# A decoder layer's softplus as a product of squared terms, and copies and sums of squares moved to ScalarE

## The chip, the cores and the metric

The kernel runs on one core of one Trainium2 chip. The metric is the time of one execution in device microseconds; a lower number is better. Engines are called as the profile calls them: PE (TensorE; PEld is its weight load), DVE (VectorE), ACT (ScalarE), POOL (GpSimd) and SP (SyncE, which issues most DMAs).

## The reference

One decoder layer on a batch of 4 rows of 512 tokens of width 512, in float32: an attention of 16 small heads with one shared key and value, a selective state-space mixer on a second input, a grouped-query attention with a mixture of 8 experts (two per token), each followed by a sum and a norm. The parts that the change touches:

```python
# mixer, per row: x is the convolved and silu'd input (512 channels x 512 steps)
dt = jax.nn.softplus(dt_low @ dt_proj_w + dt_proj_b)
def step(state, inp):                    # 16 states per channel
    d, b, c, u = inp
    dA = jnp.exp(d[..., None] * A)
    state = state * dA + (d * u)[..., None] * b[:, None, :]
    return state, jnp.einsum('bdn,bn->bd', state, c)
# second attention: 16 query heads, 4 key heads of 128
q = rmsnorm(q, q_norm_w)
k = rmsnorm(k, k_norm_w)
q, k = apply_rope(q), apply_rope(k)
attn = softmax(causal(q @ k.T / sqrt(128))) @ v
```

## The kernel before

Each engine has its own program, written out by hand, and engines meet at semaphores only. `go` is an ACTIVATE on ACT; `tt`, `ts` and `stt` are two-input, scalar and scalar-then-two-input operations of DVE or POOL; `wait` and `wait1` hold the engine until a count is reached; `x.by(ins)` lets an instruction raise signal `x`. Every engine runs its own list in order, so that whatever it waits for holds up all that is written behind.

**Mixer.** 512 inner channels are 4 blocks `c` of 128 partitions, with 16 states `n` each: 64 slots `i = 16 c + n` per row. A slot is an exponential `dA` on ACT (`decay`, L832, two slots ahead), on DVE `dBu = du * B` (L1112) and the scan over 512 steps (L1117), on POOL `hc = st * C` (L1432), and on PE an identity matmul that adds `hc` into the output bank (`add`, L494). The rows of B and C for a slot come by a DMA on SP into `bcr`, a ring of 3, each issued once `hc` of three slots earlier is done. `dtv` is the step size, `du` first the argument of softplus and then dt times the input `uc`.

**Softplus** of block c + 1 is made while block c's slots run: with x the argument, DVE makes |x| at n = 0 (`absolute`, L1091), ACT exp(-|x|) at n = 1 (`fall`, L824), DVE at n = 3 z = e / (e + 2) (`argument`: L1096, a reciprocal L1097, L1098), and POOL from n = 3 to 13 a series of 14 operations of 128x512 (`chain`, L1404 to L1419): the square of z, a polynomial of degree 5 in it, times z, plus max(x, 0), and `du` as the product with `uc`. Slot 0 of a block waits for this `du` on DVE and ACT. Block 0's chain has no slots to lie between: it runs in one piece, in row 0 ahead of the first attention, in later rows on POOL after the first queries of the second attention.

**Where slots run.** All 64 slots of row 0 lie in row 0's own first attention, two to each of 32 units (one unit is two of its 16 heads for one tile of 128 queries). For rows 1 to 3, 44 of the 64 lie in the second attention of the row before: two per head from head 2 on (`head_slot`) and four between key groups (`gap_slot`), and the other 20 in the row's own first attention. So the program is: prologue, first attention of row 0 (105 to 372 us of the profile), then three times second attention with slots (409 to 764, 933 to 1289, 1463 to 1817) and first attention, a last second attention without slots (1985 to 2285), and the experts (to 2812).

**Second attention.** Four key groups of four heads. For a head, PE makes scores in four tiles of up to 512 columns, DVE their maxima, ACT the exps with their sums (`exps2`, L957, tiles 3 and 2 then 1 and 0), PE turns the exps (L451) into banks 4 and 5. Three copies bring them to SBUF: ACT 128x512 (L986), DVE 128x512 (L1295, signal `pt2v_out`) and ACT 128x256 (L992); PE then multiplies with the values (L699). ACT's slots stand before the first copy and before the last. The norm of queries and keys goes from PSUM through a Square on ACT (L923, L948) and a `reduce_sum` per head on DVE (L1222, L1239, signals `ksum`, `qsum`) to an inverse root on POOL; DVE rotates the same tile.

Of the kernel before, what the change touches and what calls it, by code (L numbers as in the profile page):

```python
# [19 lines left out]
def fitted_atanh(degree):  # L20

    points = np.cos(np.pi * (np.arange(40) + 0.5) / 40)
    w = (points + 1.0) / 18.0
    z = np.sqrt(w)
    line = np.polynomial.chebyshev.Chebyshev.fit(w, 2.0 * np.arctanh(z) / z, degree, domain=[0.0, 1.0 / 9.0])
    return line.convert(kind=np.polynomial.Polynomial, domain=[-1, 1], window=[-1, 1]).coef
# [36 lines left out]
SERIES = [float(x) for x in fitted_atanh(5)[::-1]]  # L63
CHAIN = 13
# [56 lines left out]
def build(nc, a, out):  # L121
# [3 lines left out]
    with sems, ctx:  # L125
# [41 lines left out]
        minus_half = rb("minus_half", [P, 4])  # L167
# [27 lines left out]
        zb, z2b = rb("zb", [P, T]), rb("z2b", [P, T])  # L195
# [36 lines left out]
        gs1, gsm, gs2 = signal("g_step1", 3 * NT), signal("g_stepm", NC * CHAIN), signal("g_step2", 2 * NT + KV * NT)  # L232
# [17 lines left out]
        xc_ok, abs_ok, z_ok = signal("xc_ok", NC), signal("abs_ok", NC), signal("z_ok", NC)  # L250
# [12 lines left out]
        ksum, k2_rot, qsum, q2_rot = signal("ksum", NT), signal("k2_rot", NT), signal("qsum", KV * NT), signal("q2_rot", KV * NT)  # L263
# [28 lines left out]
        def counted(engine, b):  # L292
# [9 lines left out]
            (a_neg, a["alog"].rearrange("(c p) n -> p c n", p=P)), (dskip, a["dskip"]),  # L302
# [494 lines left out]
        def _(act):  # L797
            go = nc.scalar.activation

            def mixer(wait, wait1):  # L800
# [24 lines left out]

                def decay(i):
                    c, n = divmod(i, NS)
                    if n == 0:
                        wait1(dug_ok, c + 1)
                    if i >= AHEAD:  # L830
                        wait1(scan_ok, i - AHEAD + 1)
                    dA_ok.by(go(dA[:, i % AHEAD, :], dtv[:, c % 2, :], ACT.Exp, scale=a_neg[:, c, n:n + 1]))  # L832

                def slot(i):
# [71 lines left out]
            def second_attention(wait, wait1, r, ahead):  # L906
                pad, silu, x_dbl, delta, fall, slot = mixer(wait, wait1)
# [30 lines left out]
                for c in range(KV):  # L938
                    first, last_head = G2 * c, G2 * c + G2 - 1

                    def queries(c, t):
                        n = NT * c + t
                        wait(q2_ps, n + 1)
                        if n >= 2:
                            wait(qsum, n - 1)
                        else:
                            wait(ksum, NT)
                        qsq.by(go(sqj[:, n % 2, :], ps[:, t, :], ACT.Square))  # L948
# [18 lines left out]
                    if c == 0:  # L967
# [61 lines left out]
            pad, silu, x_dbl, delta, fall, slot = mixer(wait, wait1)  # L1029
# [9 lines left out]
            fall(0)  # L1039
            first_attention(wait, wait1, 0, lambda u: unit_steps(u, False), slot)  # L1040
# [19 lines left out]
        def _(v):  # L1060
# [9 lines left out]
            def mixer(wait, wait1, r):  # L1070
# [34 lines left out]
                def slot(i):  # L1105
# [15 lines left out]
                    if n == 3 and c + 1 < NC:  # L1121
                        argument(c + 1)
# [3 lines left out]
                return taps, absolute, argument, finish, slot  # L1126
# [78 lines left out]
            def second_attention(wait, wait1, r, ahead):  # L1205
                step = stepper(vs2, wait)
                taps, absolute, argument, finish, slot = mixer(wait, wait1, r + 1)
# [24 lines left out]
                def rotate_query(c, t):  # L1232
# [6 lines left out]
                    qsum.by(nc.vector.reduce_sum(ssq[:, t, :], sqj[:, (NT * c + t) % 2, :].rearrange("p (h d) -> p h d", h=4), AX.X))  # L1239
# [8 lines left out]
                for c in range(KV):  # L1248
# [30 lines left out]
                    if c == 0 and ahead:  # L1279
                        argument(0)  # L1280
                    for h in range(first, last_head + 1):
                        if h < last_head:
# [3 lines left out]
                            minus2(h + 1)  # L1286
                        if ahead:
# [77 lines left out]
            taps, absolute, argument, finish, slot = mixer(wait, wait1, 0)  # L1365
# [3 lines left out]
            argument(0)  # L1369
            first_attention(wait, wait1, 0, lambda u: unit_steps(u, False), slot, finish)  # L1370
            assert vs1.n == V_STEPS1 and vsm.n == V_STEPSM, (vs1.n, vsm.n)
            with v.Fori(0, B - 1) as b:
# [3 lines left out]
                taps, absolute, argument, finish, slot = mixer(wait, wait1, b + 1)  # L1376
# [7 lines left out]
        def _(pool):  # L1384
# [9 lines left out]
            def mixer(wait1, r):  # L1394

                def chain(c, k):

                    z, z2, q = zb[:], z2b[:], dtv[:, c % 2, :]

                    if k == 0:  # L1400
                        wait1(z_ok, c + 1)
                        if c >= 2:
                            wait1(dA_ok, NS * (c - 1))
                        gsm.by(tt(z2, z, z, ALU.mult))  # L1404
                    elif k == 1:
                        gsm.by(ts(q, z2, SERIES[0], SERIES[1], ALU.mult, ALU.add))
                    elif k < 10:
                        if k % 2 == 0:
                            gsm.by(tt(q, q, z2, ALU.mult))
                        else:  # L1410
                            gsm.by(ts(q, q, SERIES[(k + 1) // 2], None, ALU.add))
                    elif k == 10:
                        gsm.by(tt(q, q, z, ALU.mult))
                    elif k == 11:
                        gsm.by(ts(z2, du[:, c, :], 0.0, None, ALU.max))
                    elif k == 12:
                        gsm.by(tt(q, q, z2, ALU.add))
# [20 lines left out]
                return chain, slot  # L1438
# [16 lines left out]
            def second_attention(wait, wait1, r, ahead):  # L1455
                chain, slot = mixer(wait1, r + 1)
# [4 lines left out]
                for t in range(NT):  # L1461
                    wait(ksum, t + 1)
                    rms_root(ssq[:, t, :], rms[:, t, :], D2, krms)

                def queries(c, t):
# [4 lines left out]
                    wait(qsum, NT * c + t + 1)  # L1470
# [4 lines left out]
                if ahead:  # L1475
# [444 lines left out]
```

How the kernel before makes its waits and increments, by code:

```python
            def wait(s, k):  # L275
                value = base[s.per] + k if k else base[s.per]
                if not (isinstance(value, int) and value <= 0):
                    engine.wait_ge(s.handle, value)
# [1 line left out]
            def wait1(s, k):  # L280
                value = base[s.per] + (s.per + k)
                if not (isinstance(value, int) and value <= 0):
                    engine.wait_ge(s.handle, value)
# [38 lines left out]
        @block.sync  # L322
# [22 lines left out]
                def states():  # L345
                    wait1(xdbl_out, 1)
                    sp.dma_start(bc_dram[r1].rearrange("n (s t) -> (n s) t", s=2), xdbl[RK:XR, :]).then_inc(bc_stored, 16)
                    sp.wait_ge(bc_stored, r1 * 16 + 16)
                    for i in range(RING):
                        rows_of(i)
# [58 lines left out]
                    for u in range(UNITS):  # L410
                        for i in unit_steps(u, now):
                            slot(i)
            for s in (stored, *moe.values()):
                sp.sem_inc(s, 1)
            for dst, src in CONST:
                sp.dma_start(dst[:], src).then_inc(loaded, 16)
            sp.dma_start(cT, a["cT"][0].rearrange("(k p) t -> p k t", p=P)).then_inc(cT_in, 16)
            sp.dma_start(xT[:], a["xT"][0].rearrange("(k p) t -> p k t", p=P)).then_inc(xT_in, 16)
            sp.wait_ge(zero_ok, 1)
            sp.dma_start(slot_dram.rearrange("(n p) d -> p n d", p=P), wide(x1[:, 0:1, :], 1, BLOCKS)).then_inc(zero_ok, 16)
            chunk(1, wo1)
            sp.wait_ge(folded, FOLDS)
```

## Time and profile before

| | |
|---|---|
| time, median of 3 runs | 2809.64 us (2808.6 to 2817.9) |
| the profiled execution | 2814.49 us, span 2812.6 |
| busy share of the span | PE 80%, DVE 57%, ACT 34%, POOL 33% |
| mean granted clock of PE | 0.905 |

The profile's rows follow below in numbered groups. In a row of a timeline the first number is the start in us and the second the duration; a name in the brackets at its end is what the engine waited for. In a row of groups, the count is how many instructions of one line and shape there are over the whole kernel; behind the first bar are the busy time in us and the mean in ns, behind the second the engine's idle time just before them, with what ended most of it.

### The profile page before, as it was taken

To read this page: it belongs to the slowest core of one execution; us is meant where nothing else is said; L and a number is where in the kernel's file an instruction comes from. 1 tells how busy PE (TensorE), PEld (TensorE's weight loads), DVE (VectorE), ACT (ScalarE), POOL (GpSimd) and SP (SyncE) were. 2 spreads that over 40 slices of the span, in tenths; PEclk is the share of its full clock that TensorE was granted. 3 is DMA by queue.
4 is the path that set the end of the run, shared out by engine and by line. 5 is a ranking of instruction groups with operands and counts; after the bars stand their busy time and mean duration, and the time that the engine had idled before them with its cause. 6 is when DMAs were issued, how large, how long until landed. Compare 5 with 4: busy or idle time off the path is not lost. (4 is left out here: it accounts for less than half of the span.)

```text
span 2812.6 us, 31833 instructions
## 1 busy us (share of the span) xinstructions
PE 2246.1 (80%) x8079; PEld 1162.3 (41%) x8080; DVE 1592.5 (57%) x2487; ACT 954.8 (34%) x2343; POOL 925.0 (33%) x854
## 2 busy tenths in 40 slices
PE   2676779889898889889978889998899834888870
PEld 0232234444444444445434444443455522445440
DVE  3298875778667667774865777667544420111116
ACT  1243323333455243333723333455233311222210
POOL 0377732536512155544223536512200022000006
PEclk8677689999989989998999999989999967999995
DMA  7133411233332113333212233331100046411127
GB/s 272 73 131 123 146 60 69 83 112 135 116 125 77 69 53 113 112 124 138 99 39 69 83 112 135 124 118 69 59 31 30 1 169 227 144 58 54 52 65 223
DMA packets 109567, 287.74 MB, mean 102 GB/s; under 512 B 14016, under 2 KB 15552, under 8 KB 107216
## 3 DMA queue, kind: packets, MB, share of 16 engines
q1 hardware_dynamic: 104272, 269.00, 27.5%
q0 software_dynamic: 5120, 16.78, 1.8%
q8 instruction: 65, 1.06, 0.2%
q14 instruction: 110, 0.90, 0.1%
HBM read 242.86 MB, written 42.88 MB: 102 GB/s over the span
## 5 line engine op out<-in xcount | busy, mean ns | idle before, releaser
L1432 POOL TENSOR_TENSOR hc<-st,bcr 128x512 f32<-128x512 f32 x256 | 349.7, 1366 | 675.1 <-DVE st L1117 528.0
L1117 DVE TENSOR_TENSOR_SCAN st<-dA,dBu 128x512 f32<-128x512 f32 x256 | 374.2, 1462 | 30.3 <-DVE dBu L1112 0.4
L494 PE MATMUL ps<-hc,ident 128*128 128x512 f32 x512 | 309.7, 699 | 101.5 <-POOL hc L1432 77.1
L456 PE MATMUL ps<-wring,xT 128*128 128x512 f32 x768 | 344.1, 598 | 2.0 <-ACT xT L912 2.0
L456 PE MATMUL ps<-wring,attnT 128*128 128x512 f32 x640 | 281.6, 596 | 10.0 <-DVE attnT L1140 6.3
L1112 DVE TENSOR_TENSOR dBu<-du,bcr 128x512 f32<-128x512 f32 x256 | 214.2, 837 | 59.4 <-POOL du L1419 37.7
L832 ACT ACTIVATE dA<-dtv,a_neg 128x512 f32<-128x512 f32 x256 | 182.5, 720 | 155.6 <-POOL du L1419 95.0
L1785 DVE TENSOR_TENSOR hmid<-gact,ps 128x352 f32<-128x352 f32 x39 | 20.3, 522 | 378.0 <-ACT gact L1713 318.9
L451 PE MATMUL ps<-ident,prob 128*128 128x128 f32 x1280 | 202.1, 287 | 33.4 <-ACT turned L986 28.2
L456 PEld LDWEIGHTS ps<-wring,xT 128*128 128x128 f32 x768 | 144.6, 192 | 182.4 <-issue 179.6
L676 PE MATMUL ps<-kv,qT 128*128 128x512 f32 (+3 forms) x512 | 183.3, 479 | 35.0 <-ACT prob L957 33.5
L451 PEld LDWEIGHTS ps<-ident,prob 128*128 128x128 f32 x1280 | 159.1, 149 | 120.7 <-issue 69.9
L1658 PE MATMUL ps<-wgu,xT 128*128 x624 | 192.9, 462 | 5.7 <-POOLq L1833 2.9
L456 PEld LDWEIGHTS ps<-wring,attnT 128*128 128x128 f32 x640 | 122.1, 192 | 165.8 <-issue 162.6
L1253 DVE TENSOR_REDUCE mx<-ps 128x1 f32<-128x512 f32 (+3 forms) x256 | 114.8, 485 | 99.4 <-PE ps L677 97.3
L541 PE MATMUL ps<-kv,qT 32*128 32x384 f32 (+3 forms) x512 | 122.9, 553 | 60.2 <-ACT prob L871 58.5
L1843 POOL DMA_INDIRECT tok<-y_scratch,place_u x32 | 35.2, 1099 | 401.7 <-DMA y_scratch<-yo 393.7
L1390 POOL TENSOR_SCALAR rms<-ssq 128x4 f32<-128x4 f32 (+1 forms) x96 | 23.3, 243 | 436.1 <-DVE ssq L1239 247.3
L494 PEld LDWEIGHTS ps<-hc,ident 128*128 128x128 f32 x512 | 91.8, 212 | 172.2 <-POOL hc L1432 106.8
L957 ACT ACTIVATE prob<-ps,nmx,rms 128x512 f32<-128x512 f32 (+3 forms) x256 | 155.4, 619 | 11.5 <-DVE nmx L1258 11.3
L699 PE MATMUL ps<-turned,kv 128*128 128x512 f32 (+3 forms) x512 | 153.6, 444 | 0.6
L1658 PEld LDWEIGHTS ps<-wgu,xT 128*128 128x128 f32 x624 | 118.8, 191 | 84.1 <-issue 26.7
(192 smaller groups left out, 3431.1 us busy)
## 6 DMA issues: line engine op xcount, KB each, us to landing
bcr<-bc_scratch SPq DMA_DIRECT2D x256, 512.0 KB, 3.6
wring<-in_qw SPq DMA_DIRECT2D x16, 1024.0 KB, 5.1
wring<-in_ow SPq DMA_DIRECT2D x16, 1024.0 KB, 6.1
wgu<-in_wgu SPq DMA_DIRECT2D x8, 1408.0 KB, 6.7
slot_scratch<-x SPq DMA_DIRECT2D x1, 9984.0 KB, 32.3
xin<-slot_scratch SPq DMA_DIRECT2D x39, 256.0 KB, 2.6
y_scratch<-yo SPq DMA_DIRECT2D x39, 256.0 KB, 2.0
wring<-in_kvw SPq DMA_DIRECT2D x8, 1024.0 KB, 8.5
```

The source lines that it names most:

```text
L451: return nc.tensor.transpose(dst, src, ident[:])
L456: last = mm(dst, lhs(k), rhs(k), start=(k == 0), stop=(k == n - 1))
L494: ya_ps.by(mm(ps[:, 7, :], ident[:], hc[:, i % RING, :], start=(n == 0), stop=(n == NS - 1)))
L541: mm(ps[:, bank + e, 0:n], qT[g:g + 32, hg, i * P:(i + 1) * P], k1T[g:g + 32, 0:n], start=True, stop=False)
L676: mm(ps[:, i, 0:n], qT[:, h % G2, i * P:(i + 1) * P], k2T[:, c, 0:n], start=True, stop=False)
L699: last = mm(ps[:, 6, j * P:T], v2[:, j, c * D2:(c + 1) * D2], probT2[:, h % 2, at:at + T - j * P], start=(j == 0), stop=(j == NT - 1))
L832: dA_ok.by(go(dA[:, i % AHEAD, :], dtv[:, c % 2, :], ACT.Exp, scale=a_neg[:, c, n:n + 1]))
L957: p2_exp.by(go(prob[:, h % 2, STARTS[i]:STARTS[i] + n], ps[:, i, 0:n], ACT.Exp, bias=nmx[:, h % 2, i:i + 1], scale=rms[:, i, h % G2:h % G2 ...
L1112: dbu_ok.by(tt(dBu[:, i % 2, :], du[:, c, :], bcr[:, i % RING, 0, :], ALU.mult))
L1117: scan_ok.by(nc.vector.tensor_tensor_scan(st[:, i % RING, :], dA[:, i % AHEAD, :], dBu[:, i % 2, :], 0.0, ALU.mult, ALU.add))
L1432: hc_ok.by(tt(hc[:, i % RING, :], st[:, i % RING, :], bcr[:, i % RING, 1, :], ALU.mult))
L1658: last = mm(ps[:, 2 + 2 * half + s, 0:I], xT[:, s, k, :], wgu[:, bass.ds(e, 1), k, half * I:(half + 1) * I].rearrange("p o i -> p (o i)"), ...
```

## The change

- **Softplus.** log(1 + e) with e = exp(-|x|) is now e times a polynomial of degree 8 in e, written as four factors (s e + b)^2 + d. ACT makes each square with one ACTIVATE (`factor`, scale s, bias b from the constant `shift`) into a buffer of two, DVE adds d and multiplies on (`fold`), then adds max(x, 0) and makes `du` (`inputs`). In a block, factors stand at slots n = 2 to 5, folds at 3 to 6, `inputs` at 7. Reciprocal, `argument` and POOL's `chain` are gone; POOL keeps `hc` and the roots.
- **Block 0** in the row loop: ACT has factors 0 and 1 behind `fall(0)`, 2 and 3 behind the first exps; DVE folds 0 and 1 behind the first maxima, 2, 3 and `inputs` behind those of head 1.
- **The copy** `pt2v_out` of each head goes from DVE to ACT, ahead of the 128x256 copy.
- **Sums of squares** of queries and keys: four ACTIVATEs of 128 columns with a running sum instead of one of 512 and DVE's `reduce_sum`.

```diff
 # ACT, mixer
+def factor(c, k):
+    wait1(e_ok, c + 1)
+    if NF * c + k >= 2:
+        wait1(fold_ok, NF * c + k - 1)
+    factor_ok.by(go(fb[:, k % 2, :], zb[:], ACT.Square, scale=STRETCH, bias=shift[:, k:k + 1]))
 ...
-if i % NS == 1 and i // NS + 1 < NC:
-    fall(i // NS + 1)
+c, n = divmod(i, NS)
+if c + 1 < NC:
+    if n == 1:
+        fall(c + 1)
+    if 2 <= n < 2 + NF:
+        factor(c + 1, n - 2)
 # ACT, queries of the second attention (the keys alike)
-qsq.by(go(sqj[:, n % 2, :], ps[:, t, :], ACT.Square))
+for g in range(G2):
+    ins = go(sqj[:, n % 2, g * D2:(g + 1) * D2], ps[:, t, g * D2:(g + 1) * D2], ACT.Square,
+             accum_out=ssq[:, t, g:g + 1])
+qsq.by(ins)
 # DVE, mixer
-def argument(c):
-    wait1(e_ok, c + 1)
-    step(ts(z2b[:], zb[:], 2.0, None, ALU.add))
-    step(nc.vector.reciprocal(z2b[:], z2b[:]))
-    z_ok.by(tt(zb[:], z2b[:], zb[:], ALU.mult))
+def fold(c, k):
+    q = dtv[:, c % 2, :]
+    wait1(factor_ok, NF * c + k + 1)
 ...
+    fold_ok.by(stt(q, fb[:, k % 2, :], FACTORS[k][1], q if k else zb[:], ALU.add, ALU.mult))
+
+def inputs(c):
+    q = dtv[:, c % 2, :]
+    wait1(fold_ok, NF * (c + 1))
+    step(stt(q, du[:, c, :], 0.0, q, ALU.max, ALU.add))
+    dug_ok.by(tt(du[:, c, :], q, uc[:, c, :], ALU.mult))
 ...
-if n == 3 and c + 1 < NC:
-    argument(c + 1)
+if c + 1 < NC:
+    if 3 <= n < 3 + NF:
+        fold(c + 1, n - 3)
+    if n == 3 + NF:
+        inputs(c + 1)
 # DVE, second attention
-qsum.by(nc.vector.reduce_sum(ssq[:, t, :], sqj[:, (NT * c + t) % 2, :].rearrange("p (h d) -> p h d", h=4), AX.X))
 ...
-wait(pt2_ps, 3 * h + 2)
-if h >= 2:
-    wait(o2_ps, h - 1)
-pt2v_out.by(copy(probT2[:, h % 2, T:2 * T], ps[:, 5, :]))
 # ACT, second attention, per head, behind slot(head_slot(h, 1))
+wait(pt2_ps, 3 * h + 2)
+pt2v_out.by(go(probT2[:, h % 2, T:2 * T], ps[:, 5, :], ACT.Copy))
 # POOL: chain() and its places are removed
-if c + 1 < NC:
-    for k in range(CHAIN + 1):
-        if chain_slot(k) == n:
-            chain(c + 1, k)
```

DVE, slots 2 to 4 of row 0's first attention, before. L1112 is `dBu`, L1117 the scan, L1096 to L1098 the argument, L1134 and L1135 a unit's maxima:

```order
L1112 TENSOR_TENSOR dBu<-du,bcr 128x512
L1117 SCALAR_TENSOR_TENSOR st<-dA,dBu 128x512
L1112 TENSOR_TENSOR dBu<-du,bcr 128x512
L1117 SCALAR_TENSOR_TENSOR st<-dA,dBu 128x512
L1096 TENSOR_SCALAR z2b<-zb 128x512
L1097 RECIPROCAL z2b<-z2b 128x512
L1098 TENSOR_TENSOR zb<-z2b,zb 128x512
L1134 TENSOR_REDUCE mx<-ps 128x2
L1135 TENSOR_SCALAR nmx1b<-mx 128x2
L1112 TENSOR_TENSOR dBu<-du,bcr 128x512
L1117 SCALAR_TENSOR_TENSOR st<-dA,dBu 128x512
```

The same place after (`dBu` is now L1142, the scan L1147, the maxima L1167 and L1168, a fold L1122):

```order
L1142 TENSOR_TENSOR dBu<-du,bcr 128x512
L1147 SCALAR_TENSOR_TENSOR st<-dA,dBu 128x512
L1142 TENSOR_TENSOR dBu<-du,bcr 128x512
L1147 SCALAR_TENSOR_TENSOR st<-dA,dBu 128x512
L1122 SCALAR_TENSOR_TENSOR dtv<-fb,zb 128x512
L1167 TENSOR_REDUCE mx<-ps 128x2
L1168 TENSOR_SCALAR nmx1b<-mx 128x2
L1142 TENSOR_TENSOR dBu<-du,bcr 128x512
L1147 SCALAR_TENSOR_TENSOR st<-dA,dBu 128x512
L1122 SCALAR_TENSOR_TENSOR dtv<-fb,dtv 128x512
L1142 TENSOR_TENSOR dBu<-du,bcr 128x512
L1147 SCALAR_TENSOR_TENSOR st<-dA,dBu 128x512
```

The three operations in one place have become one fold behind each of four slots.

POOL in the same stretch of row 0, before: block 1's chain (L1404 to L1411) stands between `hc` (L1432):

```order
L1419 TENSOR_TENSOR du<-dtv,uc 128x512
L1432 TENSOR_TENSOR hc<-st,bcr 128x512 x4
L1404 TENSOR_TENSOR z2b<-zb 128x512
L1406 TENSOR_SCALAR dtv<-z2b 128x512
L1432 TENSOR_TENSOR hc<-st,bcr 128x512
L1409 TENSOR_TENSOR dtv<-dtv,z2b 128x512
L1411 TENSOR_SCALAR dtv<-dtv 128x512
L1432 TENSOR_TENSOR hc<-st,bcr 128x512
```

After, POOL's list for the whole of row 0's mixer and the roots (L1424, L1426) behind it:

```order
L1438 TENSOR_TENSOR hc<-st,bcr 128x512 x64
L1424 TENSOR_SCALAR rstd<-mv 128x1
L1426 TENSOR_TENSOR rstd<-rstd,minus_half 128x1
L1424 TENSOR_SCALAR rstd<-mv 128x1
L1426 TENSOR_TENSOR rstd<-rstd,minus_half 128x1
```

All 64 `hc` now follow one another with nothing between.

ACT in a head of the last row's second attention, before: the first copy (L986), exps (L957), the second copy (L992), the sums (L965):

```order
L986 ACTIVATE turned<-ps 128x512
L957 ACTIVATE prob,den<-ps,nmx,rms 128x512
L957 ACTIVATE prob,den<-ps,nmx,rms 128x384
L992 ACTIVATE turned<-ps 128x256
L957 ACTIVATE prob,den<-ps,nmx,rms 128x256
L957 ACTIVATE prob,den<-ps,nmx,rms 128x128
L965 ACTIVATE turned<-ps 128x512
```

After, with the first copy at L1003, exps at L969, the second copy at L1011 and the sums at L977:

```order
L1003 ACTIVATE turned<-ps 128x512
L969 ACTIVATE prob,den<-ps,nmx,rms 128x512
L969 ACTIVATE prob,den<-ps,nmx,rms 128x384
L1009 ACTIVATE turned<-ps 128x512
L1011 ACTIVATE turned<-ps 128x256
L969 ACTIVATE prob,den<-ps,nmx,rms 128x256
L969 ACTIVATE prob,den<-ps,nmx,rms 128x128
L977 ACTIVATE turned<-ps 128x512
```

The copy that came from DVE (L1009) stands between the two pairs of exps; in rows with a mixer, the second slot of the head stands just ahead of it.

## Rows read from the trace of the kernel before

**Rows 1.** Windows of row 0's first channel and of row 1: span; PE, PEld, DVE, ACT, POOL; clock.

```profile
128.00:192.00 64.00, 43.53 (x142) 18.90 (x142) 57.38 (x54) 30.52 (x66) 48.85 (x30) 0.71 0.33 116
...
545.00:625.00 80.00, 69.91 (x240) 36.64 (x238) 58.91 (x85) 28.14 (x65) 32.31 (x28) 0.96 0.35 118
```

**Rows 2.** Timeline of DVE in row 0: start, us, operation, [idle before and its releaser].

```profile
127.79 0.69 DVE L1112 TENSOR_TENSOR dBu<-du,bcr 128x512 f32<-128x512 f32 x1 [17.12 <-POOL du L1419]
...
134.77 0.68 DVE L1112 TENSOR_TENSOR dBu<-du,bcr 128x512 f32<-128x512 f32 x1
...
321.82 0.68 DVE L1112 TENSOR_TENSOR dBu<-du,bcr 128x512 f32<-128x512 f32 x1
...
370.61 1.50 DVE L1158 COPY rope<-rden1b 128x512 f32<-128x512 f32 x1
```

**Rows 3.** Timeline of all engines in one unit of row 0's channel 3.

```profile
341.73 0.68 DVE L1112 TENSOR_TENSOR dBu<-du,bcr 128x512 f32<-128x512 f32 x1
...
341.85 0.37 ACT L871 ACTIVATE prob<-ps,nmx1b 128x128 f32<-128x128 f32 x1 [0.43 <-DVE nmx1b L1135]
...
342.20 0.36 ACT L871 ACTIVATE prob<-ps,nmx1b 128x128 f32<-128x128 f32 x1
...
342.49 1.23 DVE L1117 TENSOR_TENSOR_SCAN st<-dA,dBu 128x512 f32<-128x512 f32 x1
...
343.85 1.57 POOL L1432 TENSOR_TENSOR hc<-st,bcr 128x512 f32<-128x512 f32 x1 [2.06 <-DVE st L1117]
...
344.39 2.12 DVE L1117 TENSOR_TENSOR_SCAN st<-dA,dBu 128x512 f32<-128x512 f32 x1
...
347.85 0.68 DVE L1112 TENSOR_TENSOR dBu<-du,bcr 128x512 f32<-128x512 f32 x1
```

**Rows 4.** Groups by line and form, DVE: busy, mean ns | idle before, releaser.

```profile
L1097 DVE RECIPROCAL z2b<-z2b 128x512 f32<-128x512 f32 x16 | 53.7, 3353 | 0.6
...
L1091 DVE SCALAR_TENSOR_TENSOR zb<-du 128x512 f32<-128x512 f32 x16 | 10.8, 673 | 43.5 <-ACT du L820 43.1
```

**Rows 5.** PE's waits in row 1's second attention, 470 to 764: us, times, longest.

```profile
PE ps L494 <- POOL hc L1432: 10.4, 7, 2.8
PE ps L451 <- ACT turned L986: 8.5, 3, 5.9
PE ps L676 <- ACT prob L957: 8.1, 6, 1.6
PE ps L494 <- DVE uc L1103: 5.6, 2, 4.6
```

**Rows 6.** Timeline of ACT and PE in row 1's second attention.

```profile
497.89 1.95 ACT L832 ACTIVATE dA<-dtv,a_neg 128x512 f32<-128x512 f32 x3 [5.83 <-POOL du L1419]
...
576.21 2.32 PE L699 MATMUL ps<-turned,kv 128*128 128x512 f32 x8
...
583.28 4.11 PE L699 MATMUL ps<-turned,kv 128*128 128x512 f32 x8
```

**Rows 7.** Groups by line and form, second attention and PE's turns, whole kernel.

```profile
L1295 DVE COPY turned<-ps 128x512 f32<-128x512 f32 x64 | 42.3, 661 | 1.1 <-PE ps L451 1.1
...
L986 ACT ACTIVATE turned<-ps 128x512 f32<-128x512 f32 x64 | 37.8, 590 | 33.0 <-PE ps L451 32.7
...
L992 ACT ACTIVATE turned<-ps 128x256 f32<-128x256 f32 x64 | 24.4, 382 | 47.6 <-PE ps L451 47.2
...
L948 ACT ACTIVATE sqj<-ps 128x512 f32<-128x512 f32 x64 | 38.2, 596 | 205.5 <-PE ps L456 205.5
...
L957 ACT ACTIVATE prob<-ps,nmx,rms 128x128 f32<-128x128 f32 x64 | 29.8, 465 | 0.0
...
L957 ACT ACTIVATION_READ_ACCUMULATOR prob<-ps,nmx,rms 128x1 f32 x256 | 53.1, 207 | 0.0
...
L451 PE MATMUL ps<-ident,prob 128*128 128x128 f32 x1280 | 202.1, 287 | 33.4 <-ACT turned L986 28.2 <-ACT turned L880 4.1 <-ACT prob L888 1.0
...
L451 PE MATMUL ps<-ident,rden 128*128 128x128 f32 x256 | 41.3, 286 | 9.8 <-DVE turned L1295 9.5
```

More of the change, by code:

```diff
@@ L17, with fitted_log1p @@
 AX = mybir.AxisListType
[L20 to L26, printed above, removed]
+def fitted_log1p(degree):
+    e = (np.cos(np.pi * (np.arange(400) + 0.5) / 400) + 1.0) / 2.0
+    y = np.log1p(e) / e
+    line = np.polynomial.chebyshev.Chebyshev.fit(e, y, degree, domain=[0.0, 1.0], w=1.0 / y)
+    coef = line.convert(kind=np.polynomial.Polynomial, domain=[-1, 1], window=[-1, 1]).coef
+    roots = [z for z in np.polynomial.polynomial.polyroots(coef) if z.imag > 0]
+    assert len(roots) == degree // 2 and coef[-1] > 0
+    s = float(coef[-1]) ** (1.0 / degree)
+    return s, [(-s * z.real, (s * z.imag) ** 2) for z in roots]
 P = 128
@@ L61 @@
 FOLDS = 4 * ND
-SERIES = [float(x) for x in fitted_atanh(5)[::-1]]
-CHAIN = 13
+STRETCH, FACTORS = fitted_log1p(8)
+NF = len(FACTORS)
 UNITS = 2 * H1
@@ L906, in second_attention @@
             def second_attention(wait, wait1, r, ahead):
-                pad, silu, x_dbl, delta, fall, slot = mixer(wait, wait1)
+                pad, silu, x_dbl, delta, fall, factor, slot = mixer(wait, wait1)
                 def hidden_out(t):
@@ L921, in second_attention @@
                     if t >= 2:
-                        wait(ksum, t - 1)
-                    ksq.by(go(sqj[:, t % 2, :], ps[:, KBANKS[t], :], ACT.Square))
+                        wait(ksq, t - 1)
+                    for g in range(KV):
+                        ins = go(sqj[:, t % 2, g * D2:(g + 1) * D2], ps[:, KBANKS[t], g * D2:(g + 1) * D2], ACT.Square,
+                                 accum_out=ssq[:, t, g:g + 1])
+                    ksq.by(ins)
                     if t + 2 < NT:
@@ L977, in second_attention @@
                     exps2(first, [3, 2, 1, 0])
+                    if c == 0 and ahead:
+                        factor(0, 2)
+                        factor(0, 3)
                     for h in range(first, last_head + 1):
@@ L1028, in _ @@
             wait, wait1 = waits(act, fixed(-1))
-            pad, silu, x_dbl, delta, fall, slot = mixer(wait, wait1)
+            pad, silu, x_dbl, delta, fall, factor, slot = mixer(wait, wait1)
             for c in range(NC):
@@ L1039, in _ @@
             fall(0)
+            for k in range(NF):
+                factor(0, k)
             first_attention(wait, wait1, 0, lambda u: unit_steps(u, False), slot)
@@ L1206, in second_attention @@
                 step = stepper(vs2, wait)
-                taps, absolute, argument, finish, slot = mixer(wait, wait1, r + 1)
+                taps, absolute, fold, inputs, finish, slot = mixer(wait, wait1, r + 1)
                 def rotate(src, t, cos, sin):
@@ L1286, in second_attention @@
                             minus2(h + 1)
+                        if ahead and h == 0:
+                            fold(0, 2)
+                            fold(0, 3)
+                            inputs(0)
                         if ahead:
@@ L1364, in _ @@
             wait, wait1 = waits(v, fixed(-1))
-            taps, absolute, argument, finish, slot = mixer(wait, wait1, 0)
+            taps, absolute, fold, inputs, finish, slot = mixer(wait, wait1, 0)
             for c in range(NC):
@@ L1368, in _ @@
             absolute(0)
-            argument(0)
+            for k in range(NF):
+                fold(0, k)
+            inputs(0)
             first_attention(wait, wait1, 0, lambda u: unit_steps(u, False), slot, finish)
@@ L1375, in _ @@
                 second_attention(wait, wait1, b, True)
-                taps, absolute, argument, finish, slot = mixer(wait, wait1, b + 1)
+                taps, absolute, fold, inputs, finish, slot = mixer(wait, wait1, b + 1)
                 first_attention(wait, wait1, b + 1, lambda u: unit_steps(u, True), slot, finish)
@@ L1455, in second_attention @@
             def second_attention(wait, wait1, r, ahead):
-                chain, slot = mixer(wait1, r + 1)
+                slot = mixer(wait1, r + 1)
                 def rms_root(src, dst, width, ok, scale=1.0):
@@ L1474, in second_attention @@
                     queries(0, t)
-                if ahead:
-                    for k in range(CHAIN + 1):
-                        chain(0, k)
                 for c in range(KV):
@@ L1497, in _ @@
             wait, wait1 = waits(pool, fixed(-1))
-            chain, slot = mixer(wait1, 0)
-            for k in range(CHAIN + 1):
-                chain(0, k)
+            slot = mixer(wait1, 0)
             first_attention(wait1, lambda u: unit_steps(u, False), slot)
```

74 lines of the change are left out of this document (26 added, 48 removed).

## The prediction

> **What bounds the kernel now.** I read the windows by stage first, since the kernel is a string of stages with different limits. In row 0's first attention the busy digits already tell it [rows 1]: from 128 to 192 us DVE is busy 57.38 of 64 us and POOL 48.85, PE 43.53 at a granted clock of 0.71. In the second attention of a later row (545 to 625) PE has 69.91 of 80 us, DVE 58.91, ACT 28.14. So row 0's mixer is bound by DVE, with POOL in its way; rows 1 to 3 are bound by PE, which loses time to waits; ACT has room in both.
>
> Then I read DVE's timeline at the start of row 0's slots [rows 2]. Slot 0's `dBu` starts at 127.79 after 17.12 us in which DVE waited for `du` from POOL's series. From there to the first slot of channel 3 (321.82) are three channels: 194.0 / 3 = 64.7 us for 16 slots each, or 8 units of two slots.
>
> Third, how one unit runs with no series on POOL [rows 3]. Channel 3 has no next channel to prepare. Two `dBu` that stand a unit apart start at 341.73 and 347.85: 6.12 us. The scan at 342.49 took 1.23 us with POOL idle; that at 344.39, with POOL's `hc` (343.85, 1.57 us) beside it, took 2.12. DVE and POOL thus hold each other up where both read SBUF, and POOL's work is paid for by DVE too. A wide unit of channel 0 (127.79 to 134.77) took 6.98 us [rows 2], of which about 0.6 is the absolute value of the next channel, so 6.38.
>
> Last, PE's waits in row 1's second attention [rows 5], all that lies between a PE-bound stage and its end: 10.4 us for `hc`, 8.5 for ACT's turned copy (5.9 of it at once), 8.1 for the exps, 5.6 for the convolution's output `uc`. Over the whole kernel PE waited 28.2 us for that turned copy [rows 7], about three times the 8.5, so the three rows are alike.
>
> **Row 0: the start.** The series of channel 0 goes from POOL. Before, DVE's reciprocal (3.35 us, [rows 4]) and two short steps come ahead of POOL's 14 operations. After, four factors (ACT) and four folds (DVE) overlap in a chain of two buffers, so the chain costs about four folds and two operations for `inputs`. A fold is a two-input operation on 128x512 that the trace doesn't have; nearest is the absolute value (L1091), 0.67 us. Six of those are 4.0 us, about what the reciprocal and its neighbours took, so DVE reaches slot 0 when it now begins to wait, and the 17.1 us go.
>
> **Row 0: three channels.** A channel after is 8 units of 6.12 to 6.38, plus the next channel's absolute value 0.67, four folds 2.7, `inputs` 1.4, the previous channel's end (a fold's kind, 0.7), and the normaliser's spread, 1.5 (370.61, [rows 2]) with 0.2 for small steps: 56.1 to 58.2, and I take 57.7. That is 7.0 less than 64.7, and 21 for the three channels that prepare one. Together 38. PE's 43.5 us [rows 1] would fill 75% of such a channel and more in the wide units, so not all arrives: I take 33. Bounds: if each fold and `inputs` step is stretched by POOL as the scan is (2.12 / 1.23, so 0.67 becomes 1.16), the channel is 61.2 and three save 10, less about 3 for PE: 24 with the start. With the short unit and no loss on PE it is 43.
>
> **Rows 1 to 3, second attention.** Here `du` of channel 0 comes late: ACT's first `dA` of the row waits 5.83 us for it (497.89, [rows 6]); behind that `dA` in ACT's queue stands the turned copy, and PE waits for that copy. With the series on ACT and DVE, spread over slots, this goes: of 8.5 I take 7.7. PE's 10.4 for `hc` come while POOL does pieces of the series between two `hc`; POOL then has nothing else in a slot, so I take 8.4. Of the wait for `uc` 1.5, as DVE loses the reciprocal (one lump of 3.35 us in its queue, ahead of a max, a scan or `uc`); of that for exps 1.2, as their maxima stand in the same queue; and 0.7 of the copy (L1295) moved from DVE. After such a stall PE runs slow: eight `values` matmuls took 2.32 us at 576.21 and 4.11 at 583.28, right after a stall [rows 6]. Two such places a row make 3.5. Sum 23.
>
> Given back: ACT gets, per row, 16 factors, 16 copies and longer sums of squares. The copy costs 0.66 us on DVE, and its twin on ACT (L986) 0.59 [rows 7]. It is put ahead of the second turned copy (L992), where ACT idled 47.6 us in 64 heads waiting for PE, 0.74 a head, so that wait hides it; without this cover it is 0.59 a head and late for the next head's exps. The factor is an ACTIVATE of that same size, 0.6, in a head in which ACT has room. The query squares were one ACTIVATE of 0.60 for 512 columns (L948); now four of 128 columns. Such a pair of ACTIVATE and accumulator read can follow one another in 0.35 us (341.85 to 342.20, [rows 3]) and at most costs 0.47 + 0.21 [rows 7], so 1.4 to 2.7, and I take 1.5, near the pipelined row; DVE's `reduce_sum` of about that extra goes, on the same path to the root. I take 2.5 back for ACT at heads with both a copy and a factor and 0.5 for the first queries: 3. Net 20 a row, 60 for three. Bounds: 12 (17 of the stalls, 5 back) to 27 (nothing back, and the clock one time more).
>
> **The rest.** First attentions of rows 1 to 3 are full of PE work and keep the folds and factors they already had room for: 1 each, 3. The last row has no mixer; PE waits 9.5 us in all for the copy on DVE (L451, [rows 7]), most of it there: I take 2.5 saved, 0.5 lost in the queries, so 2; 0 to 8 for the two together. The loaded constant and experts: nothing.
>
> **Sum.** 33 + 60 + 5 = 98. The profiled execution took 2814.5 us (span 2812.6), the median of three runs is 2809.6, and they reach from 2808.6 to 2817.9; I subtract from the middle of the two, 2812: **2714**. Its own range is 132 to 60 off: 2680 to 2752.
>
> **Rivals.** *B, only row 0 and the late `du`.* PE's waits for `hc` and exps may come from the lock between DVE and POOL over `hc` itself, which stays, not from the series. For it: `hc` alone slows a scan [rows 3]. Against: POOL has half as much to do. Then 33 + 3 x 7 = 54: 2758. *C, the clock follows.* With stalls gone PE might stay at full clock in more places (0.71 in row 0, 0.96 in the row loop, [rows 1]). Row 0 43, 27 a row, first attentions 9, last row 5: 138, so 2674. Against: in row 0 PE idles in each unit however short. *E, nothing.* 16 folds a row beside `hc` cost 1.16 each and take the place of the reciprocals, and PE's waits only change name; within 0.3%, about what a measurement of this kernel can tell from no change. Against: the 17 us at the start don't depend on it.
>
> *D, slower: ACT becomes the bound in the second attention.* The moved copy and the factor stand in ACT's queue ahead of exps [1, 0] of the next head. If neither is covered, a head is late by 0.59 for the copy, 0.6 for the factor and 0.74 when the copy's wait comes instead of beside: 1.95, say 2.0. PE's next scores wait for these exps. Over 64 heads that is 128 against the 98: 2812 + 30 = 2842. It turns slower from 98 / 64 = 1.5 us a head. For it: PE already waits 8.1 a row for exps [rows 5]. Against: ACT is busy 28 of 80 us.
>
> A rule speaks for D: the Trainium skill, "ScalarE: Activation LUTs", section "Rules for kernel authors", has simple arithmetic such as add and multiply on VectorE rather than ScalarE, which per element is up to about 3x slower in bf16. By it the moved copy and the squares would be the wrong way round, and by its factor (an estimate) the copy would be up to 2.0 us on ACT. The trace doesn't agree for these f32 copies out of PSUM: 661 ns on DVE, 590 on ACT [rows 7].
>
> **Chances.** A 0.62, B 0.18, C 0.12, E 0.03, D 0.05. ACT's idle share is why D has no more, and the 17 us with a known cause why E has so little. The range goes from 2678 (C's nearer half left out) to 2764 (B in). Faster 0.92 (A, B, C), same 0.03, slower 0.05.
>
> **What would show it.** Right: DVE's first `dBu` starts at about 111 us; row 0's channels stand 57 to 58 us apart; ACT's first `dA` in a second attention doesn't wait for `du`; PE's waits for L986's copy and `hc` are a few us a row; POOL shows only `hc` and roots. Wrong: PE's waits for exps or for the moved copy grow to ten and more a row (D); scans of 2.1 us in all slots and PE still waiting 10 us for `hc` (B); folds of over 1.2 us. If row 0's channels stay above 61 us, the lock between DVE and POOL, not the series, set them.

## The result and the profile after

The changed kernel takes 2713.3 us (median of four runs, 2709.1 to 2716.3), the kernel before 2813.4 (four runs, 2808.6 to 2817.9): a ratio of 0.9647, 95% interval 0.9628 to 0.9666. The forecast was 2714 in 2678 to 2764. The sum came out; its parts did not, as the stages show. Their borders are read from DVE's timeline (the first key rotation of a second attention, and DVE's last instruction as the end), in one profiled execution of each kernel, so that their sum can differ by some us from the difference of the medians:

| stage | before, us | after, us | change | forecast |
|---|---|---|---|---|
| to the end of row 0's mixer and first attention | 410.4 | 362.4 | -47.9 | -33 |
| row loop, first pass | 524.6 | 508.9 | -15.7 | -21 |
| second pass | 529.4 | 508.5 | -20.9 | -21 |
| third pass | 524.5 | 507.8 | -16.6 | -21 |
| last second attention and experts | 818.8 | 821.9 | +3.1 | -2 |

The windows of the changed kernel, for row 0's first three channels and for the heads of row 1's second attention, from PE's first scores to its last product with the values (span; PE, PEld, DVE, ACT, POOL with counts; granted clock, DMA share, GB/s):

```profile
109.00:164.30 55.30, 47.04 (x166) 20.95 (x166) 53.47 (x58) 33.88 (x71) 23.63 (x16) 0.80 0.41 143
164.30:221.00 56.70, 40.19 (x161) 16.66 (x160) 54.56 (x60) 30.22 (x70) 22.76 (x16) 0.93 0.44 149
221.00:276.40 55.40, 42.18 (x138) 16.85 (x136) 53.62 (x61) 27.81 (x68) 23.35 (x16) 0.77 0.43 152
...
421.70:676.50 254.80, 233.37 (x864) 127.43 (x864) 177.75 (x280) 127.03 (x362) 74.20 (x64) 0.98 0.31 110
```

The first three answer to the first of [rows 1]: POOL has halved, a channel is 55 to 57 us rather than 64, and DVE is still busy in all but 2 us of it, so row 0 is still DVE's. The fourth answers to this stretch before:

```profile
468.20:742.30 274.10, 237.45 (x864) 129.54 (x864) 207.22 (x296) 104.56 (x248) 139.07 (x111) 0.96 0.29 100
```

The same heads take 19.3 us less (19.7 and 18.7 in the other two passes). PE waits 15.2 us less there, 21.4 rather than 36.6, and its own busy time fell by 4.1 us with the same 864 matmul records: it ran at its upper level (2.4 GHz) for more of the stretch, clock 0.98 against 0.96.

DVE's timeline in row 0, the first slot and the starts of channels 1 and 3:

```profile
109.02 0.69 DVE L1142 TENSOR_TENSOR dBu<-du,bcr 128x512 f32<-128x512 f32 x1 [0.33 <-issue]
...
164.21 0.68 DVE L1142 TENSOR_TENSOR dBu<-du,bcr 128x512 f32<-128x512 f32 x1
...
276.22 0.68 DVE L1142 TENSOR_TENSOR dBu<-du,bcr 128x512 f32<-128x512 f32 x1
```

The wait of 17.12 us in [rows 2] is gone, and three channels take 167.2 us, 55.7 each.

PE's waits in row 1's second attention (us in all, times, longest), which answer to [rows 5]:

```profile
PE ps L674 <- ACT prob L969: 9.1, 8, 1.4
PE ps L492 <- DVE uc L1133: 4.0, 2, 3.5
...
PE ps L492 <- POOL hc L1438: 2.3, 2, 1.4
PE ps L449 <- ACT prob L969: 1.5, 3, 0.6
...
PE ps L449 <- ACT turned L1009: 1.3, 2, 0.7
...
PE ps L449 <- ACT turned L1003: 0.3, 1, 0.3
```

The waits for `hc` fell from 10.4 to 2.3 us and the late turned copy's from 8.5 to 0.3; those for exps did not fall.

### The profile page after: what moved, and what is told of

It reads as the page before. It is cut to its first block and busy times, and to the rows that moved or that the text cites. A ratio compares the mean times of both kernels' runs of the same rounds, so it can differ in the third digit from the quotient of the medians.

```text
span 2714.5 us, 32005 instructions
## 1 busy us (share of the span) xinstructions
PE 2218.4 (82%) x8079; PEld 1148.7 (42%) x8080; DVE 1450.7 (53%) x2391; ACT 1066.3 (39%) x3031; POOL 604.2 (22%) x630
## 5 line engine op out<-in xcount | busy, mean ns | idle before, releaser
L1438 POOL TENSOR_TENSOR hc<-st,bcr 128x512 f32<-128x512 f32 x256 | 360.8, 1409 | 1088.9 <-DVE st L1147 933.9
L1147 DVE TENSOR_TENSOR_SCAN st<-dA,dBu 128x512 f32<-128x512 f32 x256 | 342.8, 1339 | 31.7 <-ACT dA L836 1.3
L492 PE MATMUL ps<-hc,ident 128*128 128x512 f32 x512 | 293.7, 667 | 63.3 <-POOL hc L1438 38.9
L454 PE MATMUL ps<-wring,attnT 128*128 128x512 f32 x640 | 280.9, 594 | 11.6 <-DVE attnT L1173 6.3
L674 PE MATMUL ps<-kv,qT 128*128 128x512 f32 (+3 forms) x512 | 186.2, 483 | 38.2 <-ACT prob L969 36.6
L449 PE MATMUL ps<-ident,prob 128*128 128x128 f32 x1280 | 198.6, 284 | 13.8 <-ACT prob L969 7.1
L1142 DVE TENSOR_TENSOR dBu<-du,bcr 128x512 f32<-128x512 f32 x256 | 203.4, 794 | 8.5 <-DVE qrot L1272 2.3
L969 ACT ACTIVATE prob<-ps,nmx,rms 128x512 f32<-128x512 f32 (+3 forms) x256 | 156.4, 626 | 0.9 <-DVE nmx L1289 0.9
L879 ACT ACTIVATE prob<-ps,nmx1b 128x512 f32<-128x512 f32 (+3 forms) x256 | 133.6, 534 | 49.2 <-DVE nmx1b L1168 47.0
L958 ACT ACTIVATE sqj<-ps 128x128 f32<-128x128 f32 x256 | 67.4, 278 | 188.3 <-PE ps L454 188.3
```

The costliest lines, as they stand in the source:

```text
L449: return nc.tensor.transpose(dst, src, ident[:])
L454: last = mm(dst, lhs(k), rhs(k), start=(k == 0), stop=(k == n - 1))
L492: ya_ps.by(mm(ps[:, 7, :], ident[:], hc[:, i % RING, :], start=(n == 0), stop=(n == NS - 1)))
L674: mm(ps[:, i, 0:n], qT[:, h % G2, i * P:(i + 1) * P], k2T[:, c, 0:n], start=True, stop=False)
L879: last = go(prob1[:, u % 2, e, 0:n], ps[:, 2 * (u % 2) + e, 0:n], ACT.Exp, bias=nmx1b[:, u % 2, e:e + 1], scale=float(D1) ** -0.5, accum_o ...
L969: p2_exp.by(go(prob[:, h % 2, STARTS[i]:STARTS[i] + n], ps[:, i, 0:n], ACT.Exp, bias=nmx[:, h % 2, i:i + 1], scale=rms[:, i, h % G2:h % G2 ...
```

## The experiments

Ratios are to the kernel before, run on the same chip in the same session; the interval is 95%.

**The series put back beside the slots.** POOL gets 14 operations in the old places, on data that nobody waits for:

```diff
 hc_ok.by(tt(hc[:, i % RING, :], st[:, i % RING, :], bcr[:, i % RING, 1, :], ALU.mult))
+if c + 1 < NC:
+    for k in range(14):
+        if (3 + k // 2 if k < 6 else k) == n:
+            series(k)          # wk1 and the squares' second buffer, 128x512
```

> The changed kernel, and POOL again does 14 operations of 128x512 in the same places (slots 3 to 13 ahead of blocks 1 to 3) on data that nobody waits for; one scratch buffer of the squares is used for it. Theory that POOL's series holds DVE up, lock against lock, and delays hc: row 0's channels, 55.7 us apart in the changed kernel, go to 61 or more, PE's waits for hc in row 1's second attention from 2.3 us to 8 or more, and the run is 35 to 50 us slower than the changed kernel. Rival, that the reciprocal in one lump on DVE and the late du did it: channels stay under 57.5, waits for hc under 5, and the run is less than 12 us slower.

Measured: 2782.9 us, ratio 0.9890 (0.9875 to 0.9905), so about 69 us of the gain are given back by work that no engine needs. Row 0's channels are 64.8 us apart (109.1 to 303.4 for three), as before the change; `hc` waits in row 1 are 7.7 us, just under the 8 expected; the three passes of the row loop take 524.6, 526.2 and 517.6. (The squares of queries and keys have one buffer left here instead of two; the stretch in which they run, from the first key rotation to PE's first scores, is as long as in the changed kernel, 59.3 us.) DVE's groups by line within row 0's three channels show how (busy, mean ns | idle before), first the changed kernel, then this one:

```profile
L1147 DVE TENSOR_TENSOR_SCAN st<-dA,dBu 128x512 f32<-128x512 f32 x48 | 70.4, 1467 | 4.7 <-issue 0.5
L1142 DVE TENSOR_TENSOR dBu<-du,bcr 128x512 f32<-128x512 f32 x48 | 43.6, 908 | 0.3 <-issue 0.3
...
L1122 DVE SCALAR_TENSOR_TENSOR dtv<-fb,dtv 128x512 f32<-128x512 f32 x9 | 6.0, 666 | 0.0
```

```profile
L1148 DVE TENSOR_TENSOR_SCAN st<-dA,dBu 128x512 f32<-128x512 f32 x48 | 84.2, 1755 | 4.7 <-issue 0.5
L1143 DVE TENSOR_TENSOR dBu<-du,bcr 128x512 f32<-128x512 f32 x48 | 46.8, 975 | 3.3 <-DMA bcr<-bc_scratch 2.9 <-issue 0.3
...
L1123 DVE SCALAR_TENSOR_TENSOR dtv<-fb,dtv 128x512 f32<-128x512 f32 x9 | 8.5, 945 | 0.0
```

Not one DVE instruction was added, and the scans alone take 13.8 us longer. DVE is busy for 185.1 of these 194.3 us, against 161.5 of 167.2. So it pays for POOL's work by running longer, as the theory has it; the size was some 20 us above its upper end: 30 us lie in row 0 and 43 in the three passes.

**The reciprocal alone.** In the kernel before it becomes a multiply (softplus then has wrong values):

```diff
-step(nc.vector.reciprocal(z2b[:], z2b[:]))
+step(ts(z2b[:], z2b[:], 0.375, None, ALU.mult))
```

> The kernel before with the reciprocal (3.35 us on DVE) replaced by a multiply with a constant (about 0.45 us); so softplus has wrong values and only the time is meant. Theory that POOL's series is what holds row 0, and the reciprocal is paid for by the folds that took its place: DVE is free of 2.9 us a block, row 0's channels go from 64.7 to about 62, rows 1 to 3 lose a us or two of waits, and the run is 10 to 15 us faster than the kernel before. Rival, the lump of 3.35 us in DVE's queue makes PE's waits in the second attention: 25 us or more faster, with 5 us a row in those rows.

Measured: 2784.9 us, ratio 0.9906 (0.9891 to 0.9922), 26 us less than the kernel before it ran beside. Row 0 ends 11.6 us earlier (5.6 of it at the start, of which 2.6 lie before the softplus begins; channels at 62.7) and a pass of the loop is 2 to 8 us shorter. Both theories gave a part: the channels are the first one's; the total and the heads, 5 us shorter in each row (268.9 rather than 274.1), are what the rival asked for. Of PE's waits in row 1 a small part goes: `hc` from 10.4 to 8.4, exps from 8.1 to 6.8. The turned copy (8.6) and `uc` (5.6) stay, so the lump isn't what makes those. Together with the run above: its channels have folds and no reciprocal, and are as long as those of the kernel before. In row 0 folds cost DVE what the reciprocal did; the gain there is POOL's silence.

**The late `du`, first way.** In the changed kernel block 0 waits for 14 operations of POOL again:

```diff
 wait1(fold_ok, NF * (c + 1))
+if c == 0:
+    wait1(gsm, 14)             # POOL: series(0..13) behind fold_ok 2
```

> The changed kernel, with only the late start of block 0 put back: POOL runs 14 operations of 128x512 on data of no use, in row 0 ahead of the first slot and in later rows behind its first query roots, and the input of block 0 waits for them on DVE. Forecast's terms: 17 us in row 0 and about 7 in each of three rows, so 38 us slower than the changed kernel, near 2752; PE waits 5 us or more at once for the first turned copy in each row. Rival, after the run with the series beside blocks 1 to 3, which alone made the rows as long as they had been: the late du costs rows 1 to 3 next to nothing, and the run is 17 to 24 us slower, all of 17 in row 0.

Measured: 2770.3 us, ratio 0.9851 (0.9831 to 0.9871), 57 above the changed kernel: row 0 18.8, a pass 12 to 14. More than either theory. Its timeline of row 1 tells why:

```profile
467.68 0.69 DVE L1130 SCALAR_TENSOR_TENSOR dtv<-du,dtv 128x512 f32<-128x512 f32 x1 [14.91 <-POOL sqj L1442]
...
469.24 1.12 PE L450 MATMUL ps<-ident,rden 128*128 128x128 f32 x4 [13.95 <-DVE rden L1306]
```

Here the wait stands in DVE's queue ahead of the reciprocal sums that PE needs, so PE loses 13.95 us at once instead of 5.9. This variant overstates the term, and another was needed.

**The late `du`, second way.** In the kernel before, block 0's series is cut to 6 operations (block 0 gets wrong step sizes):

```diff
+if c == 0 and 2 <= k < 10:
+    return
```

> The kernel before, with block 0's series on POOL cut from 14 operations to 6 (so block 0's step sizes have wrong values; only the time is meant). Forecast's term for the late du: 7 us in each of rows 1 to 3. Eight operations of about 1.5 us are 12 us, more than the 5.8 us for which ACT's first dA waits, so that wait goes, PE's 5.9 us at once for the first turned copy with it, and each row is 6 to 7 us shorter; row 0's first slot comes 12 us earlier; in all 30 to 33 us faster than the kernel before. Rival: the stall of PE is made up later in the row or only moves to the next wait: the rows are under 3 us shorter, and the whole 12 to 20 us faster.

Measured: 2779.0 us, ratio 0.9897 (0.9876 to 0.9917), 31.5 us faster than before; by stages of the profiled execution, row 0 13.1 (2.5 of it before the softplus begins) and the passes 6.4, 10.5 and 8.9. PE's wait for the first copy in row 1, 8.5 in [rows 5]:

```profile
PE ps L494 <- POOL hc L1434: 10.4, 7, 2.8
PE ps L676 <- ACT prob L957: 8.1, 6, 1.6
PE ps L494 <- DVE uc L1103: 5.6, 2, 4.6
PE ps L451 <- ACT turned L986: 2.6, 2, 2.3
```

Of the waits shown one changed, by 5.9 us, and the others stand; 1.0 us comes back at the same turns as a wait for exps. The forecast's reading of that wait holds. In each of the three rows PE waits 5 us less in the heads, and its busy time there is 2 to 5 us shorter with the same matmuls (clock 0.98 against 0.96 in row 1): without this stall part of the clock comes back too.

**The copy and the squares undone, one by one and both.** The first puts the 128x512 copy back on DVE, the second the Square of 512 columns with DVE's `reduce_sum`; the third is the softplus alone.

```diff
 # copy back
-pt2v_out.by(go(probT2[:, h % 2, T:2 * T], ps[:, 5, :], ACT.Copy))     # ACT
 ...
+pt2v_out.by(copy(probT2[:, h % 2, T:2 * T], ps[:, 5, :]))             # DVE
 # squares back
-for g in range(G2):
-    ins = go(sqj[...g...], ps[...g...], ACT.Square, accum_out=ssq[:, t, g:g + 1])
+qsq.by(go(sqj[:, n % 2, :], ps[:, t, :], ACT.Square))
+qsum.by(nc.vector.reduce_sum(ssq[:, t, :], ...))
```

> The changed kernel with one part undone: the 128x512 copy of each head's turned tile is on DVE again. If the copy was worth what the forecast gave it (0.7 us in each of three rows, 2.5 us less in the last), this run is about 5 us slower than the changed kernel, and in the last row's second attention PE's waits for that copy come back to 6 us while its waits at the head for exps go down by less. Rival: the copy only gives a wait another name (in the changed kernel PE waits 3.8 us for the copy and 2.4 us for exps there, 6.2 together, against 6.3 before). Then this run is within 3 us of the changed kernel.

> The changed kernel with one part undone: one Square of 512 columns on ACT and a reduce on DVE again for each query and key tile. Forecast: 0.5 us per row were lost by the new form, so this run is 2 us faster, at most 3. Rival 1: the stretch of a row's keys and queries, which took 62 us before and 65 after, is longer because of the four ACTIVATEs; then it goes back to 62 and the run is 8 to 10 us faster. Rival 2: the 3 us are a lower clock of PE after the same stall as before; then the stretch stays near 65 and the run is within 3 us.

> The softplus part alone: copy and squares as before the change. If nearly the whole gain is the softplus, as the forecast has it (93 of 98 us), this is 5 us slower than the changed kernel at most, a ratio to the kernel before of 0.965 to 0.967. If the moved copy and squares carry part of it by freeing DVE, it is 10 us or more slower.

Measured: copy back 2716.9 us, ratio 0.9655 (0.9642 to 0.9668); squares back 2715.2, 0.9648 (0.9635 to 0.9661); softplus alone 2721.8, 0.9680 (0.9659 to 0.9702). The changed kernel, run a second time in a later session, has 2711.5 and 0.9647 (0.9623 to 0.9671). Each part undone is within the interval of the whole. The softplus alone is 8 to 9 us slower than the whole by the medians and ratios, between the 5 at most and the 10 or more that were expected, so the two together are perhaps worth something; but the intervals overlap, and it stays open. In the last row, which has no mixer, PE's waits show the copy at its barest (changed kernel):

```profile
PE ps L674 <- ACT prob L969: 9.2, 8, 3.0
...
PE ps L449 <- ACT turned L1009: 3.8, 8, 0.5
```

Before, PE waited 6.3 us there for DVE's copy (8 times); now 3.8 for ACT's, and 2.4 more for exps at its turns. With the copy back on DVE it waits 6.3 us for the copy again and the 2.4 are gone. The wait has another name, and the heads take as long (200.2 us from the first head's `nmx` to the last head's before, 200.8 after, 200.2 with the copy back).

**A version that should beat both.** The absolute value goes from DVE to ACT, since DVE sets row 0; then with the copy on DVE as well; then with block 0's absolute value left on DVE.

```diff
 # ACT, fall(c)
+if c:
+    wait1(dug_ok, c)
+wait1(dtp_out, c + 1)
+abs_ok.by(go(zb[:], du[:, c, :], ACT.Abs))
 wait1(abs_ok, c + 1)
 e_ok.by(go(zb[:], zb[:], ACT.Exp, scale=-1.0))
 ...
 # DVE: absolute() and its places are removed
```

> The changed kernel, and the absolute value of the argument is taken on ACT, ahead of its exponential, rather than on DVE. If DVE's time sets row 0's channels (53.5 of 55.3 us busy), 0.67 us less of it in three channels and less locking makes row 0 2 to 3 us shorter; the rows, bound by PE, stay. So 2 to 3 us faster than the changed kernel, at most 5. Rival, ACT's queue holds the slots: row 0 gets no shorter or longer.

> As the run before, and the turned copy is back on DVE. The copy by itself made no difference that could be told (ratio 0.9655 against 0.9647). If DVE has room in the second attention this is as the run before within 3 us; if ACT's queue is what the copy loads, it is faster by 2 us a row, 5 in all.

> The version with the absolute value on ACT started row 0 2.6 us later, since ACT had to take block 0's absolute value and then its exponential behind its four additions of dtb; its channels were 54.4 to 54.8 us apart against 55.2 to 56.8. Here block 0 stays on DVE, the other blocks are on ACT, and the turned copy is on DVE. Expected: first slot at 109, channels at 54.5, so row 0 ends 3 us earlier than in the changed kernel, and the whole is 3 to 6 us faster than it (about 2709 beside 2713). Rival: the later start was not the absolute value, or the row loop eats it: no difference from the changed kernel run beside it.

> The changed kernel itself, on the same chip, as the yardstick for the version beside it: 2709 to 2717 us, the same stages as in its profile.

Measured: 2715.0 us, ratio 0.9663 (0.9650 to 0.9676); 2708.7, 0.9634 (0.9617 to 0.9651); 2718.9, 0.9662 (0.9635 to 0.9689); and beside the last the changed kernel itself, 2711.5. Row 0's channels did what was expected, 54.4 to 54.8 us apart in all three. In the first two the row began later and ended no earlier (363.1 and 363.3 us against 362.4). The reason expected for that is wrong in the main: ACT's fourth addition of `dtb`, ahead of any absolute value, already started at 100.58 us against 98.08. In the third, row 0 ends 2.6 us earlier than in the changed kernel beside it (360.7 against 363.3). The whole doesn't show it, and this version's median is 7 us above that of the changed kernel, where 3 to 6 less were expected: later stages of one kernel differ by more than that from run to run (the last stage of the table took 821.9 us in one profile of the changed kernel and 819.2 in the other). No version is faster than the changed kernel beyond doubt.

## Why the prediction was right in its sum, and where it wasn't in its parts

- **Row 0, the start:** 17.1 us forecast, 18.8 measured. Of these, 1.9 lie before the softplus: block 0's exponential ended at 102.6 us and now at 100.7. From there to the first `dBu` it took 25.2 us and now 8.3, so the softplus gave 16.9. Right, and in cause: with eight of the 14 operations cut it is 12.7.
- **Row 0, three channels:** 21 less 5 for PE forecast, 26.8 measured. This step failed: "PE's 43.5 us [rows 1] would fill 75% of such a channel and more in the wide units, so not all arrives: I take 33". All arrived: PE was busy for 129.2 of the 167.2 us, at a granted clock of 0.83 rather than 0.72 over the three channels. And the channel was 55.7 rather than 57.7: from slot 8 on, two `dBu` a unit apart stand 6.1 to 6.2 us apart in eight cases of nine, near the shorter of the forecast's two units, and the normaliser's spread took 0.43 us and not 1.5. On the side of the kernel before, a wait had been overlooked. DVE's groups by line there, for the same three channels:

```profile
L1117 DVE TENSOR_TENSOR_SCAN st<-dA,dBu 128x512 f32<-128x512 f32 x48 | 80.5, 1677 | 4.7 <-DVE dBu L1112 0.4
L1112 DVE TENSOR_TENSOR dBu<-du,bcr 128x512 f32<-128x512 f32 x48 | 44.9, 935 | 32.1 <-POOL du L1419 17.1 <-DMA bcr<-bc_scratch 14.9
```

  Besides the 17.1 us for `du`, DVE waited 14.9 us for `bcr`. SP loads a slot's rows once `hc` of three slots earlier is done, and POOL's series stood between two `hc`. After the change that wait is 0.3. The forecast named only longer DVE instructions (scans did fall by 10.1 us) and left this queue out. Slots 8 to 14, here of channel 1 before and after, show what both have in common (windows as above):

```profile
223.85:251.31 27.46, 21.30 (x69) 7.60 (x69) 22.93 (x21) 8.04 (x21) 25.20 (x17) 0.75 0.39 134
```

```profile
195.48:216.16 20.68, 14.55 (x68) 6.37 (x64) 19.59 (x22) 11.16 (x28) 8.21 (x6) 1.00 0.47 154
```

  POOL, not DVE, was the fuller engine there. Over the three channels these slots took 82.9 us, POOL busy for 75.5 and DVE for 68.8; now 61.2, with 25.3 and 58.7. So 21.7 of the 26.8 us lie where POOL's own list was nearly full, which the shares of the whole channel in [rows 1] hide. In the run with the series put back, DVE waits only 2.9 us for `bcr`, as it is itself slower, and the channel is as long. I read this as two limits of which the later counts; no run tests that.

  The tail of row 0, from channel 3's first slot on, is 2.3 us shorter than before. That goes with PE's granted clock and not with the softplus: from the last slot's `dBu` on it takes 42.8 us at 0.83 before and 40.6 at 0.91 after, but 42.6 at 0.83 in the last of the versions above, which has the changed softplus too.
- **Rows 1 to 3, waits:** `hc` 8.4 us forecast to go, 8.1 gone; the turned copy 7.7 and 8.2; `uc` 1.5 and 1.6. Right in size, and for the copy in cause (the cut series). That the series on POOL also made the waits for `hc` shows in the run with it put back, where they return to 7.7. For `uc` the cause named, the reciprocal, is wrong: the wait stays 5.6 with the reciprocal gone and with the softplus alone; it is 4.5 with the copy back and 5.1 with the squares back, so it is the moved copy and sums that shorten it.
- **Exps and the moved copy:** 1.2 and 0.7 us forecast to go; this step failed. PE's waits for exps grew by 2.5 instead (8.1 to 9.1, and 1.5 at the turns), and the copy's wait went from 1.1 to 1.3. The reciprocal's 1.2 are there, 1.3 in the run without it, but the new work more than takes them back: with the softplus alone PE waits 9.7 us for exps, with all of the change 10.6. The forecast's term for what ACT gives back at the heads, 2.5, was meant for this and is too small: these terms come to 17.0 us a row, and PE's waits in the heads fell by 15.2.
- **The clock in the rows:** 3.5 us a row forecast; PE's busy time in the heads fell by 4.1, 4.5 and 3.4. So right in size. A pass of the loop gained less than forecast, 53 us for the three rather than 63, in three parts: the heads 57.7 rather than 61.5; the stretch from the first key rotation to PE's first scores 0.8 to 1.5 us longer a row where 0.5 was forecast ("the first queries"); and the first attentions, next. The second isn't the squares' doing, as it stays with them undone (59.2 us, 59.3 with them); its cause is open.
- **First attentions and last row:** 5 us forecast, 3 of them in the first attentions of rows 1 to 3. These are as long as before (96 us from first to last maximum), and no gain shows. The last row's copy brought nothing. The last stage is 3.1 us longer, about what two profiles of the changed kernel differ by there, 2.7 us.
- **Rivals:** D, that ACT becomes the bound, is out: undoing the copy or the squares gains nothing, and ACT is busy for 127.0 of 254.8 us in the heads. The rule that was weighed for it, to have simple arithmetic on VectorE, stands in the Trainium skill ("ScalarE: Activation LUTs", section "Rules for kernel authors") with a figure for bf16. For these f32 copies out of PSUM this case shows neither a cost nor a gain, with 598 ns a copy on ACT and 661 on DVE. B is out as well: the heads gained 19 us, not 7. E is out, as the time fell by 3.5%. C was half right: the clock did follow, in row 0 too, and 48 is beyond the 43 that C had there.

So errors of opposite sign met: row 0 was 15 us better than forecast, the row loop 10 us and the end 5 us worse. That the sum came within 1 us is luck. The three effects measured by themselves (69 us for the series beside the slots, 31 for a good half of block 0's series, 26 for the reciprocal) add up to more than the 100 us of the whole. Folds and factors took part of the freed time and the losses overlapped, as I read it; no run separates the two.

## What to carry to other kernels

Work on POOL that reads SBUF is not free because POOL is idle: in a stretch bound by DVE, price it by the longer DVE instructions beside it, and by what is queued behind it on POOL, here `hc` and through it a DMA ring. Average shares hide a stretch in which POOL is full, so read them slot by slot. Follow each queue to the transfers that it releases before summing. A copy moved from one engine to another ahead of the same consumer mostly renames a wait; undo such parts one by one before crediting them.

## What the runs showed of the hardware

PE's clock after a stall doesn't follow from the length of the stall. Ahead of the first heads of a row PE waits for the rotated queries, 2.53 us in the changed kernel, and then turns 12 tiles. Timeline of PE in one execution of the changed kernel (its second profile), first and second pass:

```profile
419.36 2.82 PE L449 MATMUL ps<-ident,qrot 128*128 128x128 f32 x12 [2.53 <-DVE qrot L1272]
422.62 1.12 PE L674 MATMUL ps<-kv,qT 128*128 128x512 f32 x2 [0.44 <-ACT qT L990]
```

```profile
924.98 2.82 PE L449 MATMUL ps<-ident,qrot 128*128 128x128 f32 x12 [2.53 <-DVE qrot L1272]
928.24 2.07 PE L674 MATMUL ps<-kv,qT 128*128 128x512 f32 x2 [0.45 <-ACT qT L990]
```

After the same stall, the same turns and the same short wait, the first pass goes on at the upper level (granted clock 1.00; 1.12 us for two 512-column matmuls) and the second at the lower (0.50, that is 1.2 GHz; 2.07 us). With the squares undone the turns themselves differ: after 2.50 us they take 1.63 us in the first pass and 1.52 in the second. From DVE's first key rotation to the first head's `nmx` this stretch takes 65.0 us in all three passes of the changed kernel's first profile, 62.5, 65.0 and 65.0 in its second, and 64.7, 62.4 and 62.4 with the squares undone. So a difference of 2.5 us is PE's level and not the form of the squares, and it is a part of the difference between one run and the next; what decides the level no run here shows.
